# An FFN, mixer, FFN kernel: the two partial totals joined before the last product, the last batch finished on VectorE, and the mean negated once

## The diff under test

It does three things. The totals are joined when states 0 to 14 are in them, ahead of the last state's product, which is then added to the joined total; for batches 0 to 2 the additions and their engine stay. For the last batch VectorE adds the last product and multiplies by silu(z), one half of the channels at a time (`end1`, `end0`), and GpSimd no longer does either. The normalisation negates the mean once (a 128x4 instruction), and adds it where it subtracted it. All five `ORDER` strings are new.

```diff
+        m_end = [sem(f"m_end{h}") for h in range(NH)]
 ...
-            dve="""  ...  fnopqnpqopnqoffrbffc dfegffffffffg"""
+            dve="""  ...  qnfopqtsfrb cfdfegffffffffg"""
 ...
+        SUMS = 2
 ...
                 nc.gpsimd.tensor_scalar(rstd[:, :], mv[:, :, 1], EPS, None, ALU.add).then_inc(power, 1)
+                nc.gpsimd.tensor_scalar(mv[:, :, 0], mv[:, :, 0], -1.0, None, ALU.mult)
 ...
                     ins = nc.gpsimd.tensor_scalar(norm[:, t, :], src[:, t, :], mv[:, t, 0:1], rstd[:, t:t + 1],
-                                                  ALU.subtract, ALU.mult)
+                                                  ALU.add, ALU.mult)
 ...
                 if st == "sum":
-                    total = u[:, m % 2, :, :] if s_ % 2 == 0 else y_odd[:, :, :]
+                    total = u[:, m % 2, :, :] if s_ % 2 == 0 or s_ == S - 1 else y_odd[:, :, :]
 ...
+                    elif s_ == S - 1:
+                        pool.wait_ge(m_join, m + 1)
 ...
                 if st == "join":
-                    pool.wait_ge(m_sum, 2 * n + 2)
+                    pool.wait_ge(m_sum, SUMS * n + 1)
+                    pool.wait_ge(*added(S * n + S - 3))
 ...
                 if st == "gather":
-                    pool.wait_ge(m_join, n + 1)
+                    pool.wait_ge(m_sum, SUMS * n + 2)
 ...
                 if st == "outproj":
-                    pe.wait_ge(m_y, n + 1)
+                    if n < B - 1:
+                        pe.wait_ge(m_y, n + 1)
+                    else:
+                        for h in range(NH):
+                            pe.wait_ge(m_end[h], 2)
 ...
+                if st in ("end0", "end1"):
+                    h, last = int(st[-1]), B * S - 1
+                    total, z = u[:, (B - 1) % 2, h, :], zg[:, (B - 1) % 2, h, :]
+                    dve.wait_ge(m_join, B)
+                    dve.wait_ge(m_read[h], last + 1)
+                    nc.vector.tensor_tensor(total, total, read[:, last % NREAD, h, :], ALU.add).then_inc(m_end[h], 1)
+                    dve.wait_ge(m_end[h], 1)
+                    dve.wait_ge(m_gz, NH * B)
+                    nc.vector.tensor_tensor(z, total, z, ALU.mult).then_inc(m_end[h], 1)
```

More of the change, by code:

```diff
@@ L168, in macaron_kernel @@
             dve=dict(a="w1_low", b="ln", c="xlow", d="route", e="weigh", f="scale", g="epi", h="mixer_weights", i="mln",
-                     j="m_xlo", k="conv", l="dt", m="dtu", n="scan0", o="read0", p="scan1", q="read1", r="mepi"))
+                     j="m_xlo", k="conv", l="dt", m="dtu", n="scan0", o="read0", p="scan1", q="read1", r="mepi", s="end0", t="end1"))
         ORDER = dict(
             sp="""
-                abbbbabbcddebedbeabddeddeebdeebcbddeeddabbdbeeeddeedbabbbcdebdeeddeedddeeecddeeabbdfbeeddbeddeeddeab
@@ L174, in macaron_kernel @@
-                bfebbabbbbff""",
+                abbbbabbbcdeddebadedeebddbbdeecbeddaebbbeeedddedeebddacdeeebdbddbbeeddeeddeecdabedebedbbdeeddedaebde
+                bbbabbbfffbf""",
             pool="""
-                aagggabgccgcdcccaddcdggdcccddbcgccddddcccgddccddfecdcggadccbddcccdgdccdddgccdcdgccddgccddfebcdccgcdc
-                daddcccdgddcccddcgdcgdcdccddcfdecdccgdadccgddccgddcgcddcccgddcdddfegaggggg""",
+                aaagggbgcccgdcadcccddgcgcddcbdcgcdcdddcccgddccdfgdcegdccadcbddcccddcccggdddcdcdccgddccdgfdebcdcccddg
@@ L178, in macaron_kernel @@
+                gcaddcccdddcccddccgdgdcdccdfcddcegdccaddccgddgcdcgcdcdcccddgcddgdfaggggg""",
             act="""
[L179 to L182, removed]
@@ L183, in macaron_kernel @@
-                sffrdsfffreffsrfsffrffsffsfrffsrffrfsfrffsfsfrffffffffffffbffffdffefffffffffffffffffffffffffff""",
+                abaaacfffdffeffaaafbaffdffffffffgfffffffffffffeffbffffffhfijijffiikkllfdmffnnofoppffefsfrfffsrfqfrfs
+                fffrsffrfsrfffsrfffsrbffsrfffsffhrsffrffsfijsfijirfiskkllfdrmsffnrsnooppffreffsffrfsrfffsrffrqfsfffr
+                sfrfffbsffrshfffsdrfisrfjffrisjiffrsfifsfrfefkkllrmsffnsrfnofsofrppffrfsffrfsffrqsffrfffsfrhffsfirfs
+                ffjfsriffrjfisriffsbffrsfffsrkfkllrsffmrfdsnfrsnorofefsfrppsfrfsffrfsqffrsfffrsfffrsfrffsfrfsfffrsfb
@@ L184, in macaron_kernel @@
+                frsfffrdsffesrffrffsffrsfffrsfffrsfffrsffrffsrfffsffffffffbfffdffeffffffffffffffffffffffffffff""",
             pe="""
[L185 to L188, removed]
+                baeceeeedeeeaeeceeeeeeeeefeeeeedeefeeeeeeeefafeeeeegeehhcehheeiejjeedefeeeeeeeeeeeeefaeeeeeeefefeeee
@@ L189, in macaron_kernel @@
+                eegeeeeheehehheceiejjeeffdeeeeeeeeeeefeekfeeeeeaeecegeeeheheeeheeheeefdeeiefjejeeeefeeeeeeeefeeeekeg
+                eeheeeeheehefeheaeeeeeceeeifeejjeedeeeffeeeeeeeeeeeeeeekfeeeeeaeeecefeedfeeeeeefeeeeeeeeeeeeeefeefee
+                eekeeeeaefeceeedeeefeeeeeeeeeeeeeeeeeffeeeeeeeeeeff""",
             dve="""
-                bacdaebaafffacafadebaffffchgijfkkkkdkkffeblmfnopqfnopnqofpnqopqnopfqnpqfopnqocgfnpoqinpofqnopjqnfpoq
-                kkkkpqknkdopfqnopqpnoelmnoqnfpoqfnpqfopqnornbfpoqnpqgfoipcqnodfpnqjopqnopqfnofpqnokpkqkknokekpfqnfop
@@ L192, in macaron_kernel @@
-                nqonopqfnpoqlfmpnoqnpqogfnpioqnporqffjnpobqnopnqkopfqnpqokkknpfocqfnopnqokpkqdnopnqofpqenopqnpofqnop
-                qnlmgpofqnpoqfpnoqfpnqopnqofrnpoqbnpofqnpocqnpodqefnopnqofpqnopfqnpqgopqfnopnfoqfnopqnpqopnqoffrbffc
-                dfegffffffffg""")
+                bacdaaaebcfdebafffaaafffhfgicfjkdkkkkkefblmffnpqopnoqfnpoqfnopqnopqnfopfqnopnqogpinqfcpoqfnopjqnpqok
+                pfkqkkkkndopqnopqnfopelmfnqofpqnopnqopnoqffnpoqrbgnopnqifcopnqdpoqjffpqnopnoqfnpoqnpqokekkkkknopfqnp
@@ L197, in steps @@
+                qopnqofpfnqolmnpqofnopqnpoqgfinfpqorbjnpofqnpoqfkknopnqofpnqkkopqnpqcofknkopqdnpoqfnpoqenopqnopfqnlo
+                pnqmpoqgfnpfoqnopqnpofqnofpqnporqbnofpqnpocqnfpodqenpqoffnopnqopgqnpofqnfopqnpoqfnpoqnfopqnfopqtsfrb
+                cfdfegffffffffg""")
         def steps(engine):
```

## The computation

```python
x = x + 0.5 * ffn(layernorm(x))   # 8 experts, top 2 of the gate, hidden size 512
x = x + mixer(layernorm(x))       # selective scan, 256 channels, 16 states
x = x + 0.5 * ffn(layernorm(x))   # the same weights

def layernorm(x): return (x - mean(x)) / sqrt(var(x) + 1e-5)

def ffn(x):
    gate = x @ W_gate
    mask = softmax(where(gate >= second_largest(gate), gate, -inf))
    h = relu(x @ W1[e] + b1[e])                  # every expert, every token
    return mean over e of (h @ W2[e] + b2[e]) * mask[e]

def mixer(x):
    xb, z = split(x @ in_proj_w)
    xb = silu(causal_conv4(xb))
    dt, b, c = ...                               # projections of xb
    state = exp(dt * a) * state + dt * b * xb    # over time, for each of 16 states
    y = sum over states of state * c
    return ((y + D_param * xb) * silu(z)) @ out_proj_w
```

## The kernel as it stood

| | |
|---|---|
| time, median of 3 runs | 526.37 us (523.82 to 526.81) |
| profiled execution | 524.74 us, its span 522.5 us |
| TensorE busy | 484.8 us (93%) |
| VectorE busy | 353.6 us (68%) |
| ScalarE busy | 338.3 us (65%) |
| GpSimd busy | 326.0 us (62%) |

### Profiler output for the unedited kernel

The page is one execution under the profiler, slowest core; times in us unless marked ns, Lnnn a source line. Parts: engine busy times, 40 slices in busy tenths (PEclk is TensorE's granted clock), DMA queues, the critical chain, the costliest instruction groups (busy, mean ns, idle before and its releaser), DMA issues.

```text
span 522.5 us, 5929 instructions
## 1 busy us (share of the span) xinstructions
PE 484.8 (93%) x1705; PEld 292.8 (56%) x1705; DVE 353.6 (68%) x602; ACT 338.3 (65%) x532; POOL 326.0 (62%) x240
## 2 busy tenths in 40 slices
PE   2999999999998799999899987988998999999997
PEld 1666666456665356656456544445565665666664
DVE  2324134369979888899899899989998989231111
ACT  2554545997767986587997565887856756344442
POOL 3311412069995779995889996587999877740000
PEclk9999999999999999999999999979999999999999
DMA  7840200358898885979797458799878897005000
GB/s 225 241 141 1 82 1 0 109 218 243 162 283 204 229 215 139 256 162 258 200 243 281 119 124 201 164 253 252 252 195 221 210 278 154 1 0 179 4 0 22
DMA packets 33084, 85.22 MB, mean 163 GB/s; under 512 B 4134, under 2 KB 12764, under 8 KB 33052
## 3 DMA queue, kind: packets, MB, share of 16 engines
q1 hardware_dynamic: 25564, 57.58, 33.8%
q0 software_dynamic: 7488, 27.27, 27.7%
HBM read 56.13 MB, written 1.44 MB: 110 GB/s over the span
## 4 chain that ended last, share of the span: by engine, by line
PE 50%; DVE 15%; issue 11%; POOL 10%; ACT 9%; DMA 4%; DVEq 0%; POOLq 0%; ACTq 0%
PE ye_ps L553 23%; PE z_ps L542 20%; DVE d_ps L728 7%; POOL inject L372 3%; DVE read L741 3%; DMA u<-read 3%; POOL f_xT L348 2%; PE yt_ps L567 2%; ACT d_ps L492 2%; ACT hid L431 2%; POOL conv L348 1%; DVE y_part L693 1%; DVE conv L711 1%; DMA y_odd<-read 1%; PE side_ps L606 1%
## 5 line engine op out<-in xcount | busy, mean ns | idle before, releaser
L553 PE MATMUL ye_ps<-hid,w 128*128 128x512 f32 x512 | 264.6, 599 | 4.0 <-DVE y_part L693 4.0
L431 ACT ACTIVATE hid<-z_ps,vec_cols 128x512 f32<-128x512 f32 x256 | 172.5, 682 | 109.0 <-PE z_ps L542 108.0
L542 PE MATMUL z_ps<-f_xhi,w_hi 128*128 128x512 f32 x256 | 180.4, 705 | 6.6 <-ACT hid L431 6.0
L372 POOL TENSOR_TENSOR inject<-dtu,b_bc 128x1024 f32<-128x1024 f32 x64 | 161.1, 2663 | 24.5 <-DVE dtu L723 20.7
L728 DVE TENSOR_TENSOR_SCAN d_ps<-d_ps,inject 128x512 f32<-128x512 f32 x128 | 153.3, 1220 | 14.2 <-ACT d_ps L492 10.0
L492 ACT ACTIVATE d_ps<-xpad,a_neg 128x512 f32<-128x512 f32 x128 | 86.8, 687 | 40.9 <-DVE read L741 38.6
L553 PEld LDWEIGHTS ye_ps<-hid,w 128*128 128x128 f32 x512 | 96.9, 190 | 27.9 <-issue 5.7
L693 DVE SCALAR_TENSOR_TENSOR y_part<-ye_ps,vec_cols,mask_bc 128x512 f32<-128x512 f32 x64 | 47.2, 740 | 88.3 <-PE ye_ps L553 62.7
L542 PE MATMUL z_ps<-f_xhi,w_lo 128*128 128x512 f32 x256 | 102.5, 400 | 0.0
L542 PE MATMUL z_ps<-f_xlo,w_hi 128*128 128x512 f32 x256 | 102.2, 399 | 0.1
L357 POOL TENSOR_TENSOR y_part<-y_part 128x512 f32<-128x512 f32 x30 | 44.3, 1497 | 84.0 <-DVE y_part L693 84.0
(11 more groups left out here) (100 smaller groups left out, 342.9 us busy)
## 6 DMA issues: line engine op xcount, KB each, us to landing
mask_bc<-mask_dram SPq DMA_DIRECT2D x32, 512.0 KB, 6.2
b_bc<-bc_dram SPq DMA_DIRECT2D x32, 512.0 KB, 4.9
c_bc<-bc_dram SPq DMA_DIRECT2D x32, 512.0 KB, 6.5
u<-read POOLq DMA_DIRECT2D x28, 512.0 KB, 6.0
y_odd<-read POOLq DMA_DIRECT2D x24, 512.0 KB, 6.8
w<-in_L_ffn_W_dram SPq DMA_DIRECT2D x4, 512.0 KB, 7.1
b_bc<-in_L_ffn_W_dram SPq DMA_DIRECT2D x6, 256.0 KB, 5.8
xres<-in_L_attn_x_dram SPq DMA_DIRECT2D x4, 256.0 KB, 5.5
```

Of the source, the lines that this page charges most:

```text
L372: nc.gpsimd.tensor_tensor(inject[:, n % NINJ, :, :], dtu[:, m % 2, :, :], bcast, ALU.mult).then_inc(m_inject, 1)
L431: nc.scalar.activation(hid[:, n % NHB, :], z_ps[n % 2][:, :], ACT.Relu, bias=vec_cols[:, i:i + 1]).then_inc(f_relu, 1)
L542: mm = nc.tensor.matmul(z_ps[n % 2][:, :], w[:, i // HT, cols], v[:, g % 2, :], start=(k == 0), stop=(k == 2))
L553: nc.tensor.matmul(ye_ps[e % 2][:, :], w2[:, e % E, ht, :], hid[:, v % NHB, :], start=(ht == 0), stop=(ht == HT - 1)).then_inc(f_down, 1)
```

## Timing with the edit

Faster: a run takes 1.2% less time than it did.

The changed kernel took 519.28 us (median of 4 runs, 518.67 to 520.11) against 526.0 us (median of 4) for the kernel before: a ratio of 0.9879, 95% interval 0.9854 to 0.9904, or 6.4 us less by the ratio. From here on lines of the changed kernel carry its own numbers, as do those of each experiment's kernel. In the changed kernel L351 is the normalisation (L348 before), L397 the join, L393 the last additions, L401 the multiplication by silu(z), L515 the transposition in front of an FFN pass (L509), L624 the projection (L614), L758 and L761 VectorE's two closing steps.

The account below looks back on a forecast made before the run. TensorE was taken to bound the kernel from about 405 us; before that mostly VectorE, GpSimd and issue, with TensorE short of work. 526.4 − 1.3 (start) − 3.6 (middle) = 521.5 us, range 514 to 528.

Parts of the forecast that it names:

- The price of the normalisation: GpSimd's normalising instructions: adding instead of subtracting takes an estimated 0.3 us per 128 elements against 0.79, plus a 0.24 us negation.
- The strongest way to slower: Adding costs as much as subtracting, each normalisation grows 0.24 us, TensorE starves longer: near 530 us; slower by over 1%: 0.07.
- The start: Before the first unit, TensorE waits for GpSimd's four normalising instructions; 1.3 us less, all of it on the path.
- The normalisations in the middle and at the end: Behind each of three handovers, batches 0 to 2: about 1.3 us less per normalisation, about a third counted.
- The handovers: Batches 0 to 2 to second FFN: early join saves 2.37 us latency each; with normalisations, a third counted, 3.6 us.
- The end: Last batch: VectorE, idle after its last product, could release the projection some 4 us sooner; TensorE full, so nothing counted.
- The orders: All five engine orders rearranged: can give or take a few microseconds, not counted in the sum.

## Afterwards

### Why the prediction was right in its time and half right in its reasons

The time was forecast at 521.5 us, in a range of 514 to 528, and was 519.28. The main cause of the gain is the cheaper normalisation, worth 5.8 us: with the subtraction put back alone, the changed kernel took 524.79 us (ratio 0.9989 against 0.9879). The second is the last batch's ending on VectorE, worth 4.1 us: with that ending alone put back on GpSimd, it took 523.4 us (ratio 0.9957). The intervals of these two do not overlap that of the changed kernel. The early join of batches 0 to 2 cannot be told from nothing: without it the kernel took 519.61 us, a ratio 0.002 higher, inside the intervals. Against that stand the new orders, 3.7 us dearer by themselves (529.57 us). In ratios: 1.007 for the new orders alone, less 0.011, 0.008 and 0.002 for the three edits, is 0.986; measured was 0.9879. The parts add up within their intervals. The prediction had counted 2.6 us for the normalisations, 2.4 for the early join, and nothing for the ending or the orders. That its time came within 2.2 us is partly luck: two gains that it had too small or at nothing made up for one that did not come and for a loss.

**The price of the normalisation: right in kind.** The prediction said that adding would escape what makes subtracting slow, at an estimated 0.3 us an instruction. It measured 458 ns against 791, and the negation 0.23 us. A normalisation is about 1.1 us shorter, not 1.3. (By its own estimate four instructions would have saved 1.96 us; it put 1.6 without saying why, and 1.33 was measured.) The strongest way to slower, that adding costs as much as subtracting, did not come about.

**The start: wrong.** The prediction counted 1.3 us kept from the first normalisation. In the new orders the first unit starts 0.92 us sooner than with the subtraction, and from FFN unit 4 on nothing is left of it: in unit 3 a 128x512 matmul of TensorE, at 17.48 us, still takes 1.42 us in the changed kernel, and the same one, at 18.14 us, 0.80 us in the kernel with the subtraction. The head start was spent on matmuls that stayed slow for longer; why they did, no run shows. In the old orders, with the cheap normalisation alone, it was kept (1.8 us at units 8 to 32).

**The normalisations in the middle and at the end: undersized.** Counted were 1.3 us at each of three handovers, a third of that to reach the end. There are more places than three where a normalisation counts: against the same kernel with the subtraction the lead grows from nothing at FFN unit 63 to 5.57 us at unit 223, most of it in steps of 0.8 to 2.0 us, and not all of them last (4.60 us at unit 152, 2.53 at 166). Mixer passes pay as FFN passes do, and so do the injections that stand behind a normalisation in GpSimd's list. TensorE has filler, but its list is fixed, and once it comes to a transposition whose input is late it waits (2.26 us at one with the subtraction, 0.32 with the addition).

**The handovers: wrong.** Counted were 2.37 us less latency at each of three handovers from the early join. That takes GpSimd to have time for the join ahead of the last product. It had next to none: in the kernel before it ended the addition ahead of it (state 14's) within 0.3 us of the product's end in all three batches (369.58 against 369.79 us in batch 2), and in the changed kernel the join began after the product in two of the three (batch 2: 368.65 against 368.19). From the last product's end to the multiplication's start took 5.3, 5.1 and 7.7 us before, 7.1, 6.1 and 10.4 in the changed kernel, and 7.2, 5.9 and 10.2 there with the join put back. An instruction moved ahead of an input shortens nothing where its engine gets to it only after the input has come.

**The end: wrong.** The prediction gave nothing to the ending on VectorE, because TensorE had only 0.59 us of waiting there. That was the balance of the kernel before, where TensorE's stream and the mixer's chain happened to end together: the multiplication ended at 451.03 us and the projection began at 451.63. Once the other parts bring TensorE there some 4 us sooner, the mixer's end becomes the limit: with the old ending put back in the changed kernel TensorE was there at 447.94 us and waited 3.38 us for GpSimd's multiplication. VectorE's last product itself is only 0.7 us sooner, so the rest had to come from what follows it: 2.85 us on VectorE (442.98 to 445.83) where GpSimd took 7.35 (443.68 to 451.03). VectorE was not idle right after its last product, as the prediction had it: in the kernel before it had 1.40 us of FFN work to do from 443.60 us on.

**The orders: their size was right, not their role.** "A few microseconds" either way holds for the new orders alone, 3.7 us more. But edits and orders do not simply add up: the cheap normalisation alone in the old orders took 533.46 us, 8.3 us more than before, and all edits in them 541.19 us. In the cases measured the edits pay in the new orders and not in the old ones; the new orders are no gain of their own.

### What to carry to other kernels

A wait that is near zero in the trace says what the old balance was, and not what a shorter step is worth once another one shrinks too: ask for each limit where the next one stands. Before counting a latency saved by moving a step ahead of an input, look whether the engine gets to that step before the input comes. In a kernel with fixed lists an edit that shortens a step can lose more by what it makes coincide than it wins, so judge it with lists made for it, and undo one part at a time to see what each is worth.

### What the runs showed of the hardware

A small VectorE instruction with both inputs in SBUF can wait for GpSimd. In the old orders with the cheap normalisation alone, two steps of the gate's softmax, `gshift` and `gexp`, 128x32 each, took 5.65 and 6.51 us where the kernel before has 0.24 and 0.19, and each ended within 0.1 us of the second of two injections in a row on GpSimd. That the injections held them is read from these ends; no run moved the injections alone. The changed kernel has such a case as well (`gexp`, 5.31 us at 336.58 us, with 4.09 us of waiting on TensorE behind it), so part of this price is still in it. Scans and products, which read one input from PSUM, were not held: in the kernel before a scan at 228.69 us took 1.23 us and a product at 230.05 us 0.69, beside three injections from 225.75 to 233.32 us. The Trainium skill, "SBUF — State Buffer", section "Terms", says that VectorE and GpSimd share a port pair whose lock is held for a whole instruction and that the loser "fully blocks"; the trace agrees that the loser stands still (5.65 us for 0.24), but here the wait went on through two GpSimd instructions, not one.

TensorE paid twice for such a wait. After it had stood still for 5.17 us behind `gshift`, in that same kernel, its granted clock was at the lower level, and then returned (the window, its length, then PE busy and instructions, granted clock, DMA share, GB/s):

```profile
215.00:224.00 9.00, 8.84 (x37) 1.00 0.72 197
...
230.00:236.00 6.00, 5.40 (x11) 0.50 0.65 165
236.00:242.00 6.00, 6.00 (x22) 0.97 0.72 165
```

Those 6 us hold 11 matmuls where the next 6 us hold 22: up to 3 us more on top of the wait itself, an estimate from these two rows. 0.50 is the 1.2 GHz level of the two, 1.00 the 2.4 GHz one.

GpSimd's two-operation instruction with a per-partition operand, 128x128 float32, takes 791 ns with subtract and multiply and 458 ns with add and multiply. Why, no run here shows.
